# Reordering the last two chunks of a mixture-of-weights feed-forward layer, with VectorE statistics for the final norm

## What was changed

The last two chunks (14 and 15) are worked in the order (14,0) (14,1) (15,0) (15,1) (14,2) (15,2) (14,3) (15,3), as (chunk, image); before it was chunk by chunk. For images 2 and 3 the outputs of both chunks accumulate in one PSUM group and are added to `acc` once. Chunk 15's merges are placed earlier. The norms of images 0 and 1 now take their statistics by `bn_stats` on VectorE instead of sums and squares on ScalarE, and GpSimd multiplies both by the gain. The norms of images 0, 1 and 2 are placed between the last images' matmuls. For images 2 and 3 the gain product is written back to PSUM instead of SBUF.

```diff
-        flat_tv = [tv[:].rearrange("p e d -> p (e d)") for tv in tv_pool] + [tv1[:].rearrange("p c g d -> p (c g d)")]
-        y = [flat_tv[k][:, at * NT * D:(at + 1) * NT * D].rearrange("p (t d) -> p t d", t=NT)
-             for k, at in ((0, 0), (1, 0), (2, 0), (2, 1))]
+        y = [tv[:].rearrange("p e d -> p (e d)")[:, 0:NT * D].rearrange("p (t d) -> p t d", t=NT) for tv in tv_pool]
...
         def turned_bank(b, t):
-            return (NT * b + t) % 2 if b < B - 2 else ((2, 3, 0), (4, 5, 6))[b - B + 2][t]
+            return (NT * b + t) % 2 if b < B - 2 else ((0, 1, 2), (4, 5, 6))[b - B + 2][t]
...
+        LAST = CHUNKS - 1
+        ORDER = [(c, b) for c in range(LAST - 1) for b in range(B)] + \
+            [(LAST - 1, 0), (LAST - 1, 1), (LAST, 0), (LAST, 1), (LAST - 1, 2), (LAST, 2), (LAST - 1, 3), (LAST, 3)]
+        STEADY = len(ORDER) - 7
+        def turn_of(c, b):
+            return ORDER.index((c, b))
+        def joined(c, b):
+            return c == LAST - 1 and b >= 2
+        def adds_before(turn):
+            return sum(not joined(*ORDER[n]) for n in range(turn))
...
+                    turn = turn_of(c, b)
+                    pe.wait_ge(hid_low, turn + 1)
+                    goes_on = c == LAST and joined(c - 1, b)
                     for u in range(2):
-                        if 2 * (B * c + b) + u >= 2:
-                            pe.wait_ge(added, 2 * (B * c + b) + u - 1)
+                        if 2 * adds_before(turn) + u >= 2 and not goes_on:
+                            pe.wait_ge(added, 2 * adds_before(turn) + u - 1)
                         for k in range(2):
...
                                 m = pe.matmul(ps[:, 4 + dc, 0:SE], w2[c % 2][:, wk, b, dc * P:(dc + 1) * P],
-                                              hid[:, (B * c + b) % HIDDEN_SLOTS, hk, :], start=(n == 0 and c > 0), stop=(n == 2))
+                                              hid[:, turn % HIDDEN_SLOTS, hk, :], start=(n == 0 and c > 0 and not goes_on),
+                                              stop=(n == 2 and not joined(c, b)))
                         m.then_inc(ff2_mm, 1)
...
                 def turn_rows(b):
-                    pe.wait_ge(added, 2 * (B * (CHUNKS - 1) + b) + 2)
+                    pe.wait_ge(added, 2 * adds_before(turn_of(LAST, b)) + 2)
...
+                    if b == B - 2:
+                        pe.wait_ge(hid_low, turn_of(LAST - 1, B - 1) + 1)
                     for t, (at, n) in enumerate(TILES):
                         if turned_bank(b, t) < 2 and NT * b + t >= 2:
-                            pe.wait_ge(turned, min(NT * b + t, NT * (B - 2)) - 1)
+                            pe.wait_ge(turned, min(NT * b + t, NT * (B - 2) + 1) - 1)
...
-                for c in range(CHUNKS):
-                    more = c + 1 < CHUNKS
-                    for b in range(B):
-                        for k in BEFORE[b] if more else ():
-                            merge(c + 1, k)
-                        if b + 1 < B:
-                            hidden_units(c, b + 1)
-                        elif more:
-                            hidden_units(c + 1, 0)
-                        for k in AFTER[b] if more else ():
-                            merge(c + 1, k)
-                        outputs(c, b)
-                        if not more and b:
-                            turn_rows(b - 1)
+                for turn in range(STEADY):
+                    for unit in merged_before(*ORDER[turn]):
+                        merge(*unit)
+                    hidden_units(*ORDER[turn + 1])
+                    for unit in merged_after(*ORDER[turn]):
+                        merge(*unit)
+                    outputs(*ORDER[turn])
+                merge(LAST, 3)
+                outputs(LAST - 1, 1)
+                merge(LAST, 4)
+                merge(LAST, 5)
+                hidden_units(LAST, 0)
+                hidden_units(LAST, 1)
+                outputs(LAST, 0)
+                hidden_units(LAST - 1, 2)
+                turn_rows(0)
+                outputs(LAST, 1)
+                hidden_units(LAST, 2)
+                turn_rows(1)
+                outputs(LAST - 1, 2)
+                hidden_units(LAST - 1, 3)
+                outputs(LAST, 2)
+                hidden_units(LAST, 3)
+                turn_rows(2)
+                outputs(LAST - 1, 3)
+                outputs(LAST, 3)
                 turn_rows(B - 1)
...
                 def copy_rows(b):
                     for t, (at, n) in enumerate(TILES):
                         act.wait_ge(accT_mm, NT * b + t + 1)
-                        sums_out = {"accum_out": row_sums[b][0:n, t:t + 1]} if b < B - 2 else {}
-                        nc.scalar.activation(y[b][0:n, t, :], ps[0:n, turned_bank(b, t), :], ACT.Copy,
-                                             **sums_out).then_inc(turned, 1)
...
-                def square_rows(b):
-                    act.wait_ge(centred, b + 1)
-                    act.wait_ge(pool_low, B * (CHUNKS - 1))
-                    if b:
-                        act.wait_ge(squared_rows, NT * b)
-                    for t, (at, n) in enumerate(TILES):
-                        nc.scalar.activation(unused[t][0:n], y[b][0:n, t, :], ACT.Square,
-                                             bias=centres[b][0:n, t:t + 1],
-                                             accum_out=squares[b][0:n, t:t + 1]).then_inc(squared_rows, 1)
+                        nc.scalar.copy(y[b][0:n, t, :], ps[0:n, turned_bank(b, t), :]).then_inc(turned, 1)
...
                 def root_of_variance(b):
-                    ready, done, count = (var_ready, std_ready, b + 1) if b < B - 2 else (late_var, late_std, b - B + 3)
-                    act.wait_ge(ready, count)
-                    nc.scalar.activation(std[b][:], var_eps[b][:], ACT.Sqrt).then_inc(done, 1)
+                    act.wait_ge(var_ready, b + 1)
+                    nc.scalar.activation(std[b][:], var_eps[b][:], ACT.Sqrt).then_inc(std_ready, 1)
...
+                high_part(LAST, 3)
+                pool_high_part(LAST - 1, 3)
+                high_part(LAST, 4)
+                high_part(LAST, 5)
+                pool_high_part(LAST, 0)
+                relu(LAST, 0)
+                high_hidden(LAST, 0)
+                relu(LAST, 1)
+                high_hidden(LAST, 1)
+                pool_high_part(LAST, 1)
+                relu(LAST - 1, 2)
+                high_hidden(LAST - 1, 2)
+                pool_high_part(LAST, 2)
+                copy_rows(0)
+                relu(LAST, 2)
+                high_hidden(LAST, 2)
+                pool_high_part(LAST, 3)
+                copy_rows(1)
                 root_of_variance(0)
+                relu(LAST - 1, 3)
+                high_hidden(LAST - 1, 3)
                 normalise_rows(0)
-                square_rows(1)
+                root_of_variance(1)
+                relu(LAST, 3)
+                high_hidden(LAST, 3)
+                normalise_rows(1)
                 root_of_variance(2)
-                root_of_variance(1)
-                normalise_rows(1)
                 root_of_variance(3)
...
-                        if b == 0:
-                            nc.gpsimd.tensor_tensor(y[b][0:n, t, :], y[b][0:n, t, :], norm_gain[0:n, :], ALU.mult).then_inc(multiplied, 1)
-                            pool.wait_ge(multiplied, t + 1)
-                        else:
-                            pool.wait_ge(multiplied_late, t + 1)
+                        nc.gpsimd.tensor_tensor(y[b][0:n, t, :], y[b][0:n, t, :], norm_gain[0:n, :], ALU.mult).then_inc(multiplied, 1)
+                        pool.wait_ge(multiplied, NT * b + t + 1)
...
                 def rows_of(b, t, n):
                     return y[b][0:n, t, :] if b < B - 2 else ps[0:n, turned_bank(b, t), :]
-                def centre(b):
-                    dve.wait_ge(turned, NT * b + NT)
-                    dve.tensor_scalar(centres[b][:], row_sums[b][:], -1.0 / D, None, ALU.mult).then_inc(centred, 1)
-                def variance(b):
-                    dve.wait_ge(squared_rows, NT * b + NT)
-                    dve.tensor_scalar(var_eps[b][:], squares[b][:], 1.0 / D, LN_EPS, ALU.mult, ALU.add).then_inc(var_ready, 1)
-                def shift(b):
-                    dve.wait_ge(std_ready, b + 1)
-                    mine.done(dve.reciprocal(rstd[b][:], std[b][:]))
-                    mine.settle()
-                    dve.tensor_tensor(shifts[b][:], centres[b][:], rstd[b][:], ALU.mult).then_inc(shifted, 1)
                 def statistics(b):
                     for t, (at, n) in enumerate(TILES):
-                        dve.wait_ge(accT_mm, NT * b + t + 1)
+                        dve.wait_ge(*((turned, NT * b + t + 1) if b < B - 2 else (accT_mm, NT * b + t + 1)))
                         mine.done(dve.bn_stats(stats[b % 2][0:n, t, :], rows_of(b, t, n)))
                     mine.settle()
                     for t, (at, n) in enumerate(TILES):
```

(173 more changed lines are left out.)

20 lines of the change are left out of this document (6 added, 14 removed).

## The program it belongs to

```python
W1m = W1 + jnp.einsum('be,efd->bfd', g, tv_W1)
b1m = b1 + g @ tv_b1
W2m = W2 + jnp.einsum('be,edf->bdf', g, tv_W2)
b2m = b2 + g @ tv_b2
...
h = jax.nn.relu(jnp.einsum('bsd,bfd->bsf', x, W1m) + b1m[:, None, :])
out = jnp.einsum('bsf,bdf->bsd', h, W2m) + b2m[:, None, :]
res = x + out
mu = res.mean(axis=-1, keepdims=True)
var = res.var(axis=-1, keepdims=True)
return (res - mu) * jax.lax.rsqrt(var + LN_EPS) * lng + lnb
```

## Where the time went without the edit

| | |
|---|---|
| median of 3 runs | 737.21 us |
| the profiled execution, time | 735.88 us |
| its span (core 5, the slowest) | 734.1 us |
| spans of the 8 cores | 726.6 to 734.1 us |
| PE busy | 677.1 us (92%) |
| DVE (VectorE) busy | 503.9 us (69%) |
| ACT (ScalarE) busy | 451.9 us (62%) |
| POOL (GpSimd) busy | 335.7 us (46%) |
| mean granted TensorE clock, core 5 | 0.937 |

### Profiler output for the unedited kernel

How to read it: one execution, slowest core, us unless ns; L and a number is a source line. 1 busy time by engine, 2 the same in 40 slices (tenths; PEclk the granted TensorE clock), 3 DMA queues, 4 the chain that set the end, 5 groups by cost and what they waited for, 6 DMA issues and landing times.

```text
span 734.1 us, 13110 instructions; the slowest of 8 cores (726.6 to 734.1 us)
## 1 busy us (share of the span) xinstructions
PE 677.1 (92%) x4736; PEld 620.3 (84%) x4736; DVE 503.9 (69%) x929; ACT 451.9 (62%) x1071; POOL 335.7 (46%) x261
## 2 busy tenths in 40 slices
PE   3788999999999997899999999999999999999980
PEld 2466877887887885799999999999999999999970
DVE  2477475468347536234778998889988899888767
ACT  2362760664286263213777878878788787887561
POOL 0321402212020200202867778787787877878315
PEclk9797999999999899655999999999999999999995
DMA  8900003100200250171856655766556665575103
GB/s 212 272 7 1 0 1 90 46 1 1 100 1 1 87 203 0 33 270 52 296 170 237 218 174 164 243 236 217 178 166 238 235 215 175 168 256 166 52 12 122
DMA packets 25218, 97.54 MB, mean 133 GB/s; under 512 B 3250, under 2 KB 3378, under 8 KB 21826
## 3 DMA queue, kind: packets, MB, share of 16 engines
q1 hardware_dynamic: 25154, 96.71, 40.3%
HBM read 89.98 MB, written 6.72 MB: 132 GB/s over the span
## 4 chain that ended last, share of the span: by engine, by line
PE 54%; DVE 2%; ACT 1%; issue 0%; DVEq 0%
PE ps L1119 25%; PE ps L1132 14%; PE ps L1153 13%; PE ps L1151 1%; PE ps L1177 1%; DVE out_stats L1463 0%; DVE tv_pool L1473 0%; DVE tv L1480 0%; PE ps L1169 0%; ACT sums L1247 0%; DVE products L1487 0%; ACT tv_pool L1235 0%; PE ps L1088 0%; DVE tv L1487 0%; DVE shifts L1458 0%
## 5 line engine op out<-in xcount | busy, mean ns | idle before, releaser
L1332 POOL TENSOR_TENSOR sums<-sums,products 128x512 f32<-128x512 f32 x210 | 273.8, 1330 | 114.1 <-ACT products L1276 102.3
L1119 PE MATMUL ps<-gates,tv 128*128 128x64 f32 x1536 | 192.0, 282 | 0.0
L1119 PEld LDWEIGHTS ps<-gates,tv 128*128 128x128 f32 x1536 | 190.8, 201 | 0.1
L1276 ACT ACTIVATE products<-tv_pool,pool_gates 128x256 f32<-128x256 f32 x420 | 187.4, 505 | 0.3 <-POOL sums L1332 0.3
L1206 ACT CAST w<-ps 128x512 fp32r<-128x512 f32 x98 | 57.5, 587 | 101.5 <-DVE ps L1393 99.4
L1153 PE MATMUL ps<-hid,w 128*128 128x274 f32 x768 | 112.7, 293 | 0.0
L1153 PEld LDWEIGHTS ps<-hid,w 128*128 128x128 f32 x768 | 102.2, 189 | 0.0
L1398 DVE TENSOR_TENSOR w<-ps,w 128x512 fp32r<-128x512 f32 x98 | 67.2, 686 | 23.7 <-ACT w L1206 22.8
L1416 DVE TENSOR_TENSOR acc<-ps,acc 128x546 f32<-128x546 f32 x120 | 83.3, 714 | 0.1
L1393 DVE TENSOR_TENSOR ps<-ps,base 128x512 f32<-128x512 f32 x98 | 67.5, 688 | 19.7 <-PE ps L1119 19.2
L320 POOL TENSOR_TENSOR h<-h,norm_bias 98x512 f32<-98x512 f32 (+1 forms) x12 | 15.0, 1276 | 140.2 <-DVE rows L735 140.2
(11 more groups left out here) (165 smaller groups left out, 931.3 us busy)
## 6 DMA issues: line engine op xcount, KB each, us to landing
tv<-tv_W SPq DMA_DIRECT2D x90, 512.0 KB, 5.7
tv_pool<-tv_W_pool SPq DMA_DIRECT2D x16, 1024.0 KB, 5.5
base<-shared_W SPq DMA_DIRECT2D x16, 512.0 KB, 5.0
raw_patches<-x SPq DMA_DIRECT2D x4, 588.0 KB, 6.0
x_scratch<-xT SPq DMA_DIRECT2D x2, 1096.0 KB, 6.1
x<-x_scratch SPq DMA_DIRECT2D x2, 1096.0 KB, 11.2
v<-w_qkv SPq DMA_DIRECT2D x2, 1024.0 KB, 15.1
tv<-tv_W SPq DMA_DIRECT2D x1, 2048.0 KB, 11.1
```

The source lines that it names most:

```text
L1119: m = pe.matmul(in_bank(c, k)[:, :, n * STRIPE:(n + 1) * STRIPE], lhs, gates[:], start=True, stop=True)
L1276: nc.scalar.activation(products[:, n // 2 % PRODUCTS, k], tv_pool[tc % 2][:, e], ACT.Copy, scale=pool_gates[:, 2 * pair + k, e:e + 1]).the ...
L1332: nc.gpsimd.tensor_tensor(total, total, products[:, m % PRODUCTS], ALU.add).then_inc(pooled, 1)
```

## Measured

The kernel needs nearly the same time, 0.27% more.

The change made the kernel slightly slower: 738.48 us median (737.55 to 740.69) against 737.21 us, each of nine executions, a ratio of 1.0027 with a 95% interval of 1.0016 to 1.0038, about 2 us. It lies just above the range of the prediction. The 777.95 us of the kernel before, and a few executions in the later comparisons, ran with some cores at a lower clock; the ratios leave these out.

A forecast was written before the change was run, and what follows sets the result against it. The prediction took TensorE to bound the kernel until about 710 us and VectorE after. A tail 9.5 us shorter plus 6 us of TensorE delay gave -3.5 us: 733 us, with 8 chances in 10 for 727 to 738.

The forecast's parts named there:

- The tail behind the last outputs: From the last outputs to the span's end: 14.5 us of additions, norm steps and store against 24.0, 9.5 us less.
- The moved work fits ahead of the last outputs: VectorE in the 19 us before the last outputs: work rises from 11.3 to about 17.7 us as norm steps move in.
- TensorE held some 6 us, last outputs near 716: TensorE ahead of the last outputs: waits for additions behind image 1's statistics and for ScalarE's copies delay them some 6 us.
- A tail and a delay as a sum: Whole kernel: 9.5 us off the tail plus 6 us of TensorE delay gives -3.5 us, about half a per cent.
- the forecast sign: Whole kernel: a small gain, 3.5 us less; chances 6% faster by over 2%, 91% within 2%, 3% slower by over 2%.
- The strongest way to the other side: Between the last four outputs: VectorE and ScalarE handshakes take 11 us instead of 6, ending 1.5 us above before, at 739.

## Review

### Why the prediction was wrong

The prediction was 733 us, 3.5 us less in the sum (which from 737.21 gives 733.7): 9.5 us off the tail behind the last outputs, and about 6 us for TensorE being held ahead of them. The kernel took 738.48 us, 0.27% more than before (interval 0.16 to 0.38%). Below, (14,1) is chunk 14 and image 1; the closing stretch, or closing chain, is the last 23.9 us of VectorE's work, from its low part of (14,3) at 709.48 us on.

**The main cause.** VectorE's own chain sets the end, and it got longer. Counted from the outputs of (14,1), its last instruction ends after 47.58 us before and 49.85 us after. The first 25.9 us of these are alike by definition of the cut; in the rest VectorE was busy 19.29 of 21.70 us before and 21.59 of 23.90 us after. What left that stretch is the gain multiply of image 1 (3.28 us) and small steps. What came into it instead is more: the statistics of image 1 (2.2 us), which ScalarE took before, the two additions of (15,2) and two hidden low parts (2.2 us together), which the interleaved order finishes late, and 2.4 us by which three small steps are stretched beside GpSimd, against 0.8 us of such stretching before. Net, VectorE had 2.3 us more to do there. In the 15.1 us ahead of it VectorE stood idle 7.4 us, because it waited in program order for hidden parts and sums that TensorE and ScalarE were still making. With GpSimd's norm steps left out the kernel took 2.1 us less, a ratio of 0.9998 to the kernel before. The second loss lies ahead of the closing stretch, on TensorE (the early loss below), and is of the same size: 1.74 us in the trace, 3.2 us in the times. In the traces the two are 2.48 and 1.74 us. If they add, a kernel without both would be about 2 us faster than the kernel before, an estimate from these figures; no run left out both.

**The tail behind the last outputs (right).** Expected 14.5 us against 24.0; it measured 14.05 us (722.45 to 736.5). Two small misses in it nearly cancel: the last store took 3.1 us and not 4.0, and VectorE came to the last additions 0.7 us late, being still at work for image 2.

**The moved work fits ahead of the last outputs (wrong).** VectorE was to be busy 17.7 of the last 19 us there. It was busy 14.45 of the 19 us up to 722.45, stretched steps included. When TensorE needed the additions of (15,2), VectorE was at the statistics of image 1, which stand ahead of them; its idle time lay where it waited for inputs.

**TensorE held some 6 us, last outputs near 716 (wrong).** This is the term of the sum that failed. They end at 722.45 us; counted from the outputs of (14,1) they come 11.3 us later than before (38.94 against 27.66 us). By the rows of the trace these are 0.84 us idle at 687 us and 1.51 us of slow matmuls behind it, 0.94 us more waiting for ScalarE's copies in two sets of transposes, 3.91 us waiting for the additions behind image 1's statistics, 1.47 us of transposes that now stand ahead, and 1.33 and 1.19 us of slow transposes and outputs behind that wait; together 11.2 us. The wait behind image 1's statistics and the transposes, 5.4 us together, are about the 6 us that were expected; the prediction names that wait and ScalarE's copies and does not divide the 6. Of the rest it had nothing: no clock loss (4.0 us), no burst of products on ScalarE, small steps at their undisturbed length.

**A tail and a delay as a sum.** The arithmetic is sound, but it makes TensorE's hold look like the price, and it is not. With the additions put ahead of image 1's statistics, TensorE's last outputs came 6.5 us earlier and the kernel only about 1 us (ratio 1.0013, 0.9998 to 1.0028); TensorE then waited 7.30 us for VectorE in one piece. Even that 1 us is matched in the trace by small steps that lay better beside GpSimd (1.33 us less stretching, the chain 1.30 us shorter). With image 1's statistics left out on top of that, VectorE's closing chain fell by 1.65 us. The ratio was 0.9996; its interval and that of 1.0013 overlap slightly.

**The early loss (not foreseen).** In the new order ScalarE makes its last ten products for GpSimd ahead of the high part of a merged weight, on which TensorE's merge after the next waits. The high part started 1.9 us late, TensorE idled 0.84 us, and its granted clock was 0.74 over the next 6.6 us. With the high part put ahead of the products, and nothing else changed, the trace is 1.74 us shorter up to VectorE's closing chain and the kernel took 735.68 us, a ratio of 0.9983 (0.9969 to 0.9997). On two of the eight cores of the changed kernel's profiled execution the slow clock lasted longer and this stretch took 1.55 us more still. So the change became slightly faster than the kernel before by that one move, and without this loss the forecast sign would have been right, though not the 3.5 us.

**The strongest way to the other side (came true).** The prediction named handshakes of 11 us instead of 6, ending at 739 us. The delay was 11.3 us and the time 738.48; it had been given too little weight. That the 11 us matched is in part luck: just 4.9 of these us (3.91 and 0.94) are such waits, and the delay is not what set the end.

**What stays open.** With the norms of images 0 to 2 moved behind the last additions the kernel took 745.40 us, a ratio of 1.0118, and VectorE's closing chain was 4.75 us longer than in the changed kernel: the interleaving of the norms does help. How the cost divides between the chunk order, the joining in PSUM and the statistics on VectorE was not measured, as no run changed one of these three alone. Why the slow clock behind the early wait lasted longer on some cores is not shown either.

### What to carry to other kernels

When work is moved off the tail of an engine that runs in program order, count its idle time only where its next instructions are ready; here 7.4 idle us lay just ahead of the closing stretch, and the moved work landed behind it. To learn which engine's wait sets the end, free the one that is held and see whether the end moves: 6.5 us for TensorE moved it by about 1. Small steps of a chain cost more beside GpSimd's work than their count suggests: three of them cost 2.4 us here. In a reordered stretch, look for a batch of unhurried work (here ten products) placed ahead of one instruction that another engine waits for.

### What the runs showed of the hardware

Instructions of VectorE on three elements per partition took up to seven and a half times as long beside GpSimd in the changed kernel. The variance step takes 0.17 us alone, and 0.89 and 1.28 us while GpSimd ran instructions of 1.26 to 1.31 us one after another; with those left out all of them took 0.16 to 0.17 us. Each stretched step of the kernels before and after ended at most 0.03 us behind the GpSimd instruction that was running when it began. The Trainium skill, in "SBUF — State Buffer", section "Who interferes with whom", says that VectorE and GpSimd share one pair of SBUF ports, that an instruction in a two-port mode or with two SBUF inputs contends for it, and that the loser is blocked for the whole of the other's instruction. The traces agree: no stretch (1.11 us at most in the changed kernel, 1.14 in any run) is longer than one of GpSimd's instructions, and the statistics and passes that read PSUM or a single SBUF tensor kept their length (1.88 and 2.07 us) beside it.

TensorE's granted clock fell towards its lower level (0.50, 1.2 of 2.4 GHz) after a short wait in one place and not in others. After 0.84 us of idle time ahead of the merge of unit 5, the window 687.8 to 694.4 us has a granted clock of 0.74, and the 24 matmuls there took 4.81 us instead of 3.30. A wait of 0.83 to 1.08 us at this place is followed by slow matmuls on all eight cores of the changed kernel and of the four experiments that kept ScalarE's order there. The slow time has two lengths: the merge and the 24 matmuls take 1.97 and 4.81 us on most cores, and about 3.0 and 5.4 us on the others, two of eight in the changed kernel. Yet waits of 0.73 and 0.89 us in the two sets of transposes at 699 and 704 us left it at 1.00. What tells these apart is not shown; right ahead of the first TensorE ran a merge of 64-column matmuls, ahead of the others eight transposes of 128 columns. After the wait of 3.91 us the clock was 0.50 over 2.5 us, as the transposes' 2.80 us show.
